# Another order on all five engines of a one-core attention and expert block, with half 0's queries and the projection's scaling on ScalarE

**Trace summary.** How to read it: one execution, slowest core, us unless ns; L and a number is a source line. 1 busy time by engine, 2 the same in 40 slices (tenths; PEclk the granted TensorE clock), 3 DMA queues, 4 the chain that set the end, 5 groups by cost and what they waited for, 6 DMA issues and landing times.

```text
span 43.4 us, 1198 instructions
## 1 busy us (share of the span) xinstructions
PE 37.6 (87%) x430; PEld 25.1 (58%) x430; DVE 24.9 (57%) x98; ACT 25.5 (59%) x63; POOL 14.8 (34%) x30
## 2 busy tenths in 40 slices
PE   0999979949999997699569999999999999999700
PEld 1246667336468894668259937855865676664500
DVE  0001640795999949121998929999946940466410
ACT  3900248252969999394025999399579979900000
POOL 5856256299100000009149770029300000058000
DMA  0366799510000000000000000000000000000022
GB/s 0 61 193 228 169 290 321 241 49 0 0 15 0 0 0 0 0 0 15 0 0 8 0 8 0 0 0 0 0 15 0 0 0 0 0 0 0 0 61 60
DMA packets 1237, 1.88 MB, mean 43 GB/s; under 512 B 272, under 2 KB 848, under 8 KB 1232
## 3 DMA queue, kind: packets, MB, share of 16 engines
q1 hardware_dynamic: 1232, 1.82, 13.7%
HBM read 1.68 MB, written 0.13 MB: 42 GB/s over the span
## 4 chain that ended last, share of the span: by engine, by line
PE 63%; DVE 11%; issue 6%; POOL 6%; DMA 5%; ACT 1%; SPq 1%; DVEq 0%; POOLq 0%; ACTq 0%
PE two L925 19%; PE two L942 18%; PE two L824 5%; DMA par<-params 5%; PE two L793 5%; DVE rzs L533 4%; POOL bnr L254 2%; PE two L804 2%; POOL qaff L290 2%; PE two L719 2%; PE two L906 2%; POOL rstd L259 2%; PE two L773 1%; ACT probT L376 1%; PE two L951 1%
## 5 line engine op out<-in xcount | busy, mean ns | idle before, releaser
L402 ACT ACTIVATE hg<-two,par 128x256 f32<-128x256 f32 x32 | 12.1, 490 | 1.7 <-PE two L925 1.7
L925 PE MATMUL two<-xe,w1s 64*128 64x256 f32 x64 | 8.4, 394 | 0.1
L942 PE MATMUL two<-hg,w2s 128*64 128x256 f32 x64 | 8.0, 387 | 0.0
L719 PE MATMUL two<-warm 128*128 128x512 bf16 x16 | 6.0, 491 | 1.0 <-POOL warm L240 1.0
L925 PEld LDWEIGHTS two<-xe,w1s 64*128 64x128 f32 x64 | 5.8, 186 | 1.8 <-issue 1.2
L264 POOL TENSOR_TENSOR rstd<-var,neghalf 128x2 f32<-128x2 f32 x4 | 2.8, 716 | 8.8 <-DVE var L545 8.8
L942 PEld LDWEIGHTS two<-hg,w2s 128*64 128x64 f32 x64 | 4.1, 136 | 2.9 <-issue 0.5
L626 DVE SCALAR_TENSOR_TENSOR yg<-two,par,gates 128x256 f32<-128x256 f32 x8 | 3.8, 480 | 3.0 <-PE two L942 3.0
L278 POOL TENSOR_SCALAR xe<-xn,par 128x256 f32<-128x256 f32 x6 | 3.5, 589 | 4.7 <-DVE xn L551 4.7
L719 PEld LDWEIGHTS two<-warm 128*128 128x128 bf16 x16 | 1.7, 125 | 2.9 <-issue 1.6
L285 POOL TENSOR_TENSOR acc<-yg 128x256 f32<-128x256 f32 x1 | 0.7, 732 | 7.8 <-DVE yg L626 7.8
(11 more groups left out here) (105 smaller groups left out, 61.0 us busy)
## 6 DMA issues: line engine op xcount, KB each, us to landing
w1s<-w SPq DMA_DIRECT2D x1, 512.0 KB, 5.5
w2s<-w SPq DMA_DIRECT2D x1, 512.0 KB, 6.1
wq<-wqkv SPq DMA_DIRECT2D x1, 256.0 KB, 3.3
xs<-x_split SPq DMA_DIRECT2D x1, 193.0 KB, 2.4
out<-res SPq DMA_DIRECT2D x2, 64.0 KB, 1.6
cst<-consts SPq DMA_DIRECT2D x1, 110.5 KB, 3.2
wp<-wproj SPq DMA_DIRECT2D x1, 32.0 KB, 2.9
par<-params SPq DMA_DIRECT2D x1, 30.0 KB, 2.1
```

Source lines behind the costliest of these rows:

```text
L402: act.activation(hg[:, n, k, i, :], H[n % 2][i][:, k * B * NH:(k + 1) * B * NH], ACT.Gelu, bias=par[:, c:c + 1]).then_inc(a_g, 1)
L719: pe.matmul(scratch[:, :], warm[:, :], warm[:, 0:1].broadcast_to((P, 512)), start=True, stop=True)
L925: mm = pe.matmul(H[n % 2][i][:, k * B * NH:(k + 1) * B * NH], w1s[rows, c:c + P], xe[rows, f, p, :], start=True, stop=True)
L942: mm = pe.matmul(Y[n % 2][i * C:(i + 1) * C, 0:B * NH], w2s[:, chunk(p, k, i), :], hg[:, n, k, i, :], start=(k == 0), stop=(k == CE - 1))
```

**Timings so far.**

| | us |
|---|---|
| median of 3 runs | 45.3 (45.22 to 45.72) |
| the profiled execution | 45.26 |
| its span from first to last instruction | 43.4 |
| busy: PE, ACT, DVE, POOL | 37.6, 25.5, 24.9, 14.8 |

**Task.**

```python
x = x + conv_attention(layernorm_over_channels(x))   # 8 heads of 8, 4 areas of 64 tokens per image
t = tokens(x)                                         # (2, 256, 64)
xt = layernorm(t)                                     # twice in effect: _ln_t, then the experts' own
probs = softmax(xt @ Wr + br); two best of 8 experts, weights renormalised
y_e = gelu((xn * ln_g[e] + ln_b[e]) @ W1[e] + b1[e]) @ W2[e] + b2[e]
out = t + sum over the two picked experts of weight * y_e
```

**Change tried.** No arithmetic is taken away or added. Two operations move to another engine, `q_shifted(0)` from POOL to ACT and `projection_scale` from POOL to ACT, and some inputs of experts and additions swap between DVE and POOL. The rest is another order of the calls.

```diff
 # POOL
-            q_shifted(0)
-            projection_scale()
             k_masked(2)
             k_masked(3)
             norm2(0, 0)
             norm2(0, 1)
+            expert_input(0, 0)
             expert_input(0, 1)
-            expert_input(0, 2)
             expert_input(0, 3)
             norm2(1, 0)
             norm2(1, 1)
+            expert_input(1, 2)
             expert_input(1, 1)
-            expert_input(1, 3)
-            expert_input(1, 2)
-            added(1, 0)
+            added(0, 1)
             added(1, 1)
 # ACT
+            def projection_scale():
+
+                act.wait_ge(l_wp, 16)
+                act.wait_ge(v_bn, 5)
+                act.activation(wpr[:, :], wp[:, 0:P], ACT.Copy, scale=bnst[0:C, 3:4]).then_inc(wpr_ready, 1)
...
-            k_out(0)
+            projection_scale()
             q_out(0)
             q_out(1)
+            k_out(0)
             k_out(1)
+            q_shifted(0)
             k_shifted()
+            v_blocks(0)
             q_shifted(1)
-            v_blocks(0)
             v_blocks(1)
+            scaled_wp()
             exp(0)
             exp(1)
-            scaled_wp()
             turned(0)
             turned(1)
             exp(2)
             exp(3)
-            gelu_table()
-            squares2(0)
             turned(2)
             turned(3)
+            squares2(0)
             centred2(0)
+            gelu_table()
+            squares2(1)
             centred2(1)
-            squares2(1)
             tanh(0)
 # DVE
             bn_shift()
+            bn_softmax_scale()
             centred1(1)
             centred1(0)
-            bn_softmax_scale()
             variance1(0)
             variance1(1)
-            k_scaled(0)
             q_scaled(0)
-            k_masked(0)
-            k_scaled(1)
-            k_masked(1)
-            q_scaled(1)
             normed1(0)
             normed1(1)
+            k_scaled(0)
+            k_scaled(1)
+            k_masked(0)
+            q_scaled(1)
+            k_masked(1)
...
             score_max(3)
+            projected_shift()
             score_sub(2)
             score_sub(3)
-            projected_shift()
             sum_inverse(0)
             normalise(0)
             variance2(0)
             sum_inverse(1)
+            normed2(0)
             normalise(1)
-            normed2(0)
-            expert_input(0, 0)
...
             gates_made(0)
+            expert_input(0, 2)
...
-            router5(1)
             normed2(1)
             mix(0, 0)
+            router5(1)
...
             mix(0, 2)
+            expert_input(1, 3)
             added(0, 0)
-            added(0, 1)
...
             gates_spread(1, 2)
+            mix(0, 3)
             gates_spread(1, 3)
-            mix(0, 3)
...
             mix(1, 1)
+            added(1, 0)
 # PE
             fill(bank[2])
-            project_k(0)
+            fill(bank[2])
             var1_rows(1)
             project_q(0)
+            project_k(0)
+            project_q(1)
             project_k(1)
-            project_q(1)
-            fill(bank[2])
             spread1(0)
             spread1(1)
             fill_idle()
             fill_idle()
             fill_idle()
+            project_v(0)
+            project_v(1)
             scores(0)
             scores(1)
-            project_v(0)
-            project_v(1)
             scores(2)
+            scale_wp()
             scores(3)
-            scale_wp()
-            fill_idle()
-            fill_idle()
+            shift_of_v()
             fill_idle()
             turn(0)
             turn(1)
-            shift_of_v()
+            fill_idle()
+            fill_idle()
             attend(0)
             attend(1)
             turn(2)
+            turn(3)
             centre_residual(0)
             centre_projected(0)
-            turn(3)
+            attend(2)
             var2_rows(0)
-            attend(2)
             attend(3)
+            logits(0)
             spread2(0)
             centre_residual(1)
             centre_projected(1)
-            logits(0)
             hidden(0, 0)
```

More of the change, by code:

```diff
@@ L286, in added @@
                                    yg[:, f * EP + i + 1, :], ALU.add).then_inc(pairs_added[f], 1)
[L288 to L297, removed]
             zeros()
```

**Estimate beforehand.** PE's expert matmuls from `hidden(0, 0)` on were taken as the bound, so only their start counted: minus 1.22 plus 0.26 makes minus 0.96, from 45.26 to 44.30 us. The range was 43.8 to 45.2.

**Outcome.** New time over old: 0.988, so faster.

The changed kernel takes 44.85 us (median; 44.66 to 45.02) where the kernel before takes 45.3 (45.22 to 45.72). The ratio is 0.988, with an interval of 0.984 to 0.992: 1.2% faster. The forecast was 44.3 with a range of 43.8 to 45.2, and faster by over 1% with a chance of 0.75. So the side and the range hold, and about half of the forecast gain is missing; the narrower band of 44.0 to 44.7, which had a chance of 0.57, is missed. In some executions of some kernels the granted clock was 0.93 to 0.96 of full and the time about 1 us or more longer; no time or ratio here counts them.

A forecast was written before the change was run, and what follows sets the result against it.

The forecast's parts named there:

- Part 4: The tail from `hidden(0, 0)` on: PE order unchanged, so it moves as a block; nothing booked, 0.1 without cover.
- A gap of PE in the tail that was not there before: One of the listed signs that would show the forecast wrong: PE waiting anew behind `hidden(0, 0)`; no size given.
- Part 1: Start to first score maximum: later masks delay area 1's scores, so the maxima start at 10.78, plus 0.33.
- T: Start of DVE's first scaling, taken as 7.90 us with bounds 7.85 to 8.1; the masks are timed from it.
- Part 2: First maximum to half 0's attention: `shift_of_v` ahead of the turning gives back 0.44, so the reciprocal is 0.11 earlier, 16.05.
- Part 3: Half 0's attention to `hidden(0, 0)`: earlier turnings bring `normed2(0)` forward by 1.22; POOL's expert input costs 0.26.
- thin cover: Ahead of `normed2(0)`: half 1's reciprocal and `spread2(0)` were to end within 0.05 of each other.
- The mask did not wait for POOL: Rival at DVE's `k_masked(1)`: it waits for POOL's mask, 0.61 later, 44.9, or 45.5 for both; chance 0.15.
- The weights were not late: Rival at ACT's `projection_scale`: `wp` lands late and holds the evictions; gain gone at 7.5, 45.8 at 8.0; chance 0.07.
- Half 1 still ahead: Rival at `normed2(0)`: a late `attend(3)` delays it one for one through half 1's reciprocal; 0.5 late gives 44.8; chance 0.09.
- more gain: Rival: the front loses nothing, so 0.33 comes back, 43.97, or 43.8 with fewer gaps in the tail; chance 0.12.

The follow-up runs named there:

- e1: Changed kernel with `var2_rows(1)` writing into free PSUM columns, so it no longer waits for the readers of `two[3]`; ratio 0.981 to the kernel before.
- e9: Changed kernel with `bn_softmax_scale` behind the two copies of `xc` on DVE again; ratio 0.982 to the kernel before.
- e5: Changed kernel with `shift_of_v` behind `attend(1)` on PE and `projected_shift` behind the first reciprocal on DVE; ratio 0.993 to the kernel before.
- e7: Changed kernel with the edit of e1, the front of e3, weights and their eviction late as before, the shift placed as in e5; ratio 0.978.
- e10: Changed kernel with the edits of e1, e4 and e9, and one fill fewer ahead of `attend(0)`, the other between the turnings; 44.08 us, ratio 0.971.
- e6: Changed kernel with ACT's table load and squares, and PE's `turn(3)` and `attend(2)`, back in their old places; ratio 0.998 to the kernel before.
- e2: Changed kernel with `normalise(1)` ahead of `normed2(0)` on DVE again; ratio 0.992 to the kernel before.
- e3: Changed kernel with all calls up to the first score maximum ordered as before, on all engines; ratio 0.987 to the kernel before.
- e8: Changed kernel with the edits of e4 and e1 together; ratio 0.975 to the kernel before.
- e4: Changed kernel with `k_masked(1)` ahead of `q_scaled(1)` on DVE; ratio 0.985 to the kernel before.

**Why the prediction was half right.**

The forecast for `hidden(0, 0)` was 21.75; it is 21.98. The forecast for the rest was a shift by the same amount; it shifted by 0.55 where `hidden(0, 0)` shifted by 0.73. So 0.23 are missing ahead of the tail and 0.18 in it: 0.96 - 0.23 - 0.18 = 0.55. The profiled executions differ by 0.59, the medians by 0.45, and the ratio gives 0.55. The 0.23 are a balance: 0.43 were lost on the way to the second reciprocal, 0.15 and 0.05 came back behind it through two terms that were booked too high. That so much of the forecast was left at `hidden(0, 0)` is in part luck.

**Part 4 failed as a step.** "Its PE order is unchanged, so it moves as a block" took the first instruction of the tail for its start. The second instruction group, `var2_rows(1)`, waits for half 1, and half 1 moved less than half 0: `centre_projected(1)` is at 21.67 and was at 22.03, 0.36 earlier, where `hidden(0, 0)` is 0.73 earlier. ACT's two operations on it, 22.20 to 23.04, came just in time before and come 0.3 too late now. The prediction had even worked out `centre_projected(1)` "in time" for `hidden(0, 0)`, and did not go one step further along PE's queue. Its own numbers held the wait: it had `hidden(0, 0)` 0.96 earlier and `centre_projected(1)` 0.58 (21.45 and 22.03), a difference of 0.38; the rows have 0.73 and 0.36, a difference of 0.37. "A gap of PE in the tail that was not there before" was on its list of what would prove it wrong; that is what the rows show, and e1 shows the cause.

**Part 1, the term for T, was mis-sized.** The forecast took 7.90 on the ground that PE's projections, and then the second power, hold the first scaling and not the copies' lateness. By the rows the projections do hold it, and the second power does not. The first scaling waits for `spread1(0)`, and that for the first power alone, which ended near 6.8 (half of the 1.44 from 6.07). `spread1(0)` starts at 7.50 behind `project_k(1)` (7.18), just ahead of the second power's end at 7.51, and the profile has no idle time of PE between. But these projections are late with the copies: in the kernel's text `project_q(1)` waits for `variance1(1)`, which ended at 6.57 before, at 6.74 after and at 6.54 in e9, and the first scaling is at 7.88, 8.05 and 7.86: 1.31 or 1.32 behind each time. The fill that PE lost there is made up by `project_k(1)`, which now stands behind `project_q(1)` where the fill stood. This is read from the rows and the kernel's text; in every run projections and powers moved together. So the 0.2 that `bn_softmax_scale` costs the copies goes through to T nearly whole, T is 8.05, and e9, which undoes it, gets it back. Of the lateness up to 0.07 is not the change's: DVE's first operation, which waits for the parameters, started 3.38 and not 3.31 into the execution. From T on the walk holds: `k_masked(1)` was put at T + 1.60 and is at T + 1.59.

**Part 2 had the right direction and left out the fills.** From the first maximum to the first reciprocal are 5.38 where they were 5.71 (16.16 - 10.45): of the 0.44 that the new order was to give back, 0.33 came. That e5 and e7 lose by a later place of the shift points the same way; no run put it back to its old place, between turning and attention, with all else changed. But between `turn(1)` and `attend(0)` stand two fills, in the diff, that were not costed. They take PE from 14.64 on, 0.60 us, so `attend(1)` starts 0.20 behind `turned(1)` and not 0.05: 0.15. With T's 0.15 this makes, to 0.02, the reciprocal 16.33 and not 16.05. In e10 `attend(1)` starts 0.05 behind `turned(1)` as the forecast had it, but `turned(1)` ends 0.06 later behind the first maximum, with a fill between the turnings; so its reciprocal is 5.33 behind that maximum (10.62) where the changed kernel has 5.38. The fills' place is worth less than the 0.15 suggest.

**Part 3 held in its mechanism.** e6 shows that it carries the gain. The second reciprocal is at 19.99 and not 19.56: 0.28 from the first reciprocal, and 0.15 mainly because `attend(3)` comes 0.31 behind `var2_rows(0)` (19.26 and 18.95), where the forecast had some 0.19 (18.85, and 18.77 less 0.11). `normed2(0)` is late by 0.28 only. It does not read the reciprocal, and it starts 0.87 behind the reciprocal's start where 1.02 was booked; in e6 it is 0.88, and there `spread2(0)` had ended 0.26 before it. That gives 0.15 back. `spread2(0)` ends at 20.37 + 0.43 = 20.80, just ahead of 20.86, as the prediction says of its "thin cover". The expert input on POOL costs 1.12 from `normed2(0)` to `hidden(0, 0)`, where 1.17 was booked. Whether POOL's `xe` releases `hidden(0, 0)`, as forecast, can't be told: it ends at 21.93, the weight loads of `centre_projected(1)` end at 21.97, and PE had no idle time ahead of 21.98. In e2, where `centre_projected(1)` is earlier, the row names `xe`.

**The rivals.** The mask did not wait for POOL: by line, the durations (min/median/max in ns) are, of DVE and of POOL,

```profile
L502 DVE SCALAR_TENSOR_TENSOR kmask<-kr,bnst,cst x2: 480/480/480, 9.0 to 9.6; 128x256 f32<-128x256 f32 x2
```

```profile
L270 POOL TENSOR_TENSOR kmask<-kaff,cst x2: 613/750/887, 9.7 to 10.6; 128x256 f32<-128x256 f32 x2
```

DVE's are as long as in the earlier trace rows, and POOL's first is stretched to 887 ns. PE's `scores(2)` waits for it (the mask ends at 10.60, the weight load starts at 10.67), but ahead of the turning PE's weight load still waited 0.16 for `exp(0)`, so nothing on the path is later for it. The weights were not late: `projection_scale` ran at 6.00 and the evictions behind it started on PE's results. "Half 1 still ahead" happened in small, the 0.15 of `attend(3)`, and did not reach `normed2(0)`. The other side of half 1, that its own work stands in PE's tail, was no rival and should have been one. That the front loses nothing ("more gain") did not happen. e3 shows that the front of before would not have given more beside the early weights; but 0.2 of the front's lateness was no price for anything, since e8 and e9 have their first maximum at 10.75 and take the same 5.39 from there to the first reciprocal (16.14 in both).

**What stays open.** The single differences of e2, e4, e5 and e9 are inside the intervals of the times; that they are real rests on their rows, and for e4 and e9 on e8 and e10, where they add. The spread of the changed kernel's runs (44.66 to 45.02) was not explained. The parameters' load may have a part in it, since between the profiled executions DVE's first operation moved by up to 0.29 and stands in the chain that ended last; with one trace of the changed kernel that is not shown.

**What to carry to other kernels.**

A run of one engine's rows at the end of a chain does not begin at its first row: walk its queue on until no instruction in it waits for anything outside, and forecast each of those waits with its own shift. A term that is "held by something else" needs the same question: what does that something wait for? A result put into a PSUM tensor that another result still occupies was made to wait for that result's readers here; where its writer stands in a busy engine's queue, free columns are worth a look before any reordering. And when an order is changed so that one stretch of idle time gets filled, a single instruction may not go back to its place, as e5 shows: what has filled the time now pushes what stands behind.

**What the runs showed of the hardware.**

When DVE's mask (two SBUF inputs, 128x256) and POOL's mask ran together, DVE's took 480 ns as its first mask did, with POOL idle, and POOL's was stretched, but not by the whole of the overlap. In the changed kernel DVE started 0.07 ahead; they overlap from 9.71 to 10.12, 0.41, and POOL's took 887 and not 613 ns, 0.27 more. In e8 DVE's second mask runs from 9.42 to 9.90, the overlap is 0.22, and POOL's took 687 ns, 0.07 more:

```profile
L271 POOL TENSOR_TENSOR kmask<-kaff,cst x2: 612/650/687, 9.7 to 10.3; 128x256 f32<-128x256 f32 x2
```

The Trainium skill (SBUF — State Buffer, section "SBUF: two separate sides") says that of VectorE with two SBUF inputs and GpSimd whichever starts first keeps the shared ports for its whole instruction, and the other is fully blocked. The direction agrees with the trace, the size does not: by that rule POOL's first mask in the changed kernel would end at 10.12 + 0.61 = 10.73 (an estimate from that page and the rows), and it ended at 9.71 + 0.89 = 10.60.
